# Splitting a side computation over two neighbouring groups of a gated-delta attention stage

## The chip, the cores and the metric

The kernel runs on one core of a Trainium2 chip. The metric is the device time of one execution in microseconds (us); lower is better. Engines: TensorE (PE in the rows; PEld is its weight load), VectorE (DVE), ScalarE (ACT), GpSimd (POOL), and SyncE (SP), which issues the DMAs.

## What is computed

Two transformer layers in float32 on x of 4 x 256 tokens by 256 features. Each sub-block first makes a condition from a second input f, then multiplies it with a sigmoid of x:

```python
decay = exp(-exp(w)) * (0.5 + 0.5 * tf)
ek = exp(min(f, 30));  ekv = ek * f                # k and v are both f
nf, df = forward scans of a = a*decay + ekv and b = b*decay + ek
nb, db = the same scans, backward
euk = exp(min(u + f, 30))
base = sigmoid(r) * (nf + nb - ekv + euk*f) / max(df + db - ek + euk, 1e-8)
out = base * (0.8 + 0.2 * tf)

x = x + attn0(cond0(x, f));   x = x + ffn0(cond0b(x, f))   # gated delta rule; 64 experts
x = x + mixer1(cond1(x, f));  x = x + ffn1(cond1b(x, f))   # gated mixer; 8 experts
```

attn0 projects to q, k (16 heads) and v (32 heads), runs a causal convolution of 4 taps and a SiLU, and then a gated delta rule in chunks, each with the inverse of a unit triangular matrix, a normalisation of the output and an output projection. Everything in this document happens in attn0. All of cond0b but the sigmoid of x depends on f alone, so it can be computed while attn0 runs. That is the side computation: (128 channels) x (256 tokens of one sequence) is one slice, and there are 8 slices.

## The kernel before

attn0 is `delta_phase`. It loops over 8 groups g of 2 key heads and 4 value heads. Each group goes through five stages, and each engine has its program written out by hand in that order; semaphores tie them together.

1. Decay loop, 8 turns n. TensorE makes Gram products (`gram(g, n)`) and decay exponents (`decay(g, n)`), ScalarE their Exp (`decays`, L834 and L835), VectorE four products a turn into `m` (L1128, L1132). `gram(g, 1)` first waits until all 24 convolutions of the group's features are done. `gram(g, n)` waits for the products of turn n - 2. In the same loop TensorE projects the output of group g - 1 (L512), and after turn 5 ScalarE copies blocks (`take_blocks`, L846). After the loop VectorE adds two output parts to xT (L1048) and transposes the copied blocks into `mt` (L1149).
2. Inverse. VectorE inverts 32 x 32 blocks in 31 steps of two instructions (L1162, L1165), then transposes the result (L1173). TensorE meanwhile finishes the output of g - 1, projects z (L553), transposes v (L547) and starts the feature projections of group g + 1 (L475).
3. Merges. TensorE joins the blocks to inverses of 128 x 128: `below32` (L561) waits for VectorE's transpose L1173, then `merge32`, `below64`, `merge64`, with evictions by ScalarE (`negated` L924 and others) and VectorE. Between them TensorE computes the features of g + 1 as fillers and VectorE convolves them (`fill(n)`, three instructions at L1040 for each convolution). Group 7 has no fillers, as there is no group 8.
4. Solves and crosses, with the evictions of z.
5. Mix loop, 8 turns n. TensorE: `mix` (L605, L607), `rms` (L504), `project_v(p, n - 1)`. ScalarE: Square (L976), `root(n - 2)` (an Ln and an Exp, L856 and L858), `take_tap(8 + n - 1)` (L797), that is the first tap of convolution 8 + n - 1. VectorE: `normalize(n - 1)` (L1068) and `fill(8 + n)`. POOL adds and multiplies (L1255, L1260). `project_v(p, n)` waits for convolution 8 + n - 2.

`slice_part(k, u)` on VectorE (L1070 to L1110) makes slice k in 11 parts: part 0 two bounds of f (L1082, L1083); part 1 three products and differences (L1086 to L1088); parts 2, 3, 4 and 6 a scan each; part 5 two additions and 6 also a maximum; 7 and 8 an addition each; 9 the reciprocal's correction (two instructions); 10 the result (L1110). ScalarE makes the Exp of the slice after part 0 (`slice_exp_of`, L873) and the reciprocal by Ln and Exp after part 6 (`slice_rec_of`, L878, L880). The four temporaries, `spare`, lie in `mt`, which is free in the mix loop. In the kernel before, slice g is made wholly in group g: part 0 after turn 2 of the decay loop, the Exp after turn 4, parts 1 to 6 in turn 0 of the mix loop ahead of `fill(8)`, 7 and 8 in turn 1, 9 and 10 in turn 2. SP stores slice g - 1 in DRAM and loads slice g before it loads the features' weights `wf` of group g + 1.

Of the kernel before, what the change touches and what calls it, by code (L numbers as in the profile page):

```python
# [336 lines left out]
def delta_phase(nc, ctx, a, env, keep):  # L337
# [13 lines left out]
    def sb(name, shape, dt=F32):  # L351
# [59 lines left out]
    flat_m, flat_z, flat_zs, flat_mt = (m[:].rearrange("p n x -> p (n x)"), z[:].rearrange("p v t d -> p (v t d)"),  # L411
                                        zs[:].rearrange("p v t -> p (v t)"), mt[:].rearrange("p i c -> p (i c)"))
    spare = [flat_mt[:, i * T:(i + 1) * T] for i in range(4)]

    def load_features(sp, p):
        sp.dma_start(wf[:], a["wf"][ds(p, 1), :, :, :, :].rearrange("o p c f n -> (o p) c f n")).then_inc(wf_in, 16)
# [24 lines left out]
    def sync(sp):  # L441
        def load_slice(k):
            c, s = slice_of(k)
            sp.dma_start(gb[:, 0, :], a["fT"][c * P:(c + 1) * P, s]).then_inc(slice_in, 16)

        def store_slice(k):
            c, s = slice_of(k)
            sp.wait_ge(slice_done, k + 1)
            sp.dma_start(env["gate_dram"][:, c, s], gb[:, 1, :]).then_inc(gate_out, 16)

        def group(g, first, last):
            sp.wait_ge(sel_ready, g + 1)
            sp.dma_start(wz[:], a["wz"][ds(g, 1), :, :, :, :].rearrange("o p c f n -> (o p) c f n")).then_inc(wz_in, 16)
            if not first:
                store_slice(g - 1)
                load_slice(g)
            if not last:
                sp.wait_ge(conv0_ready, (g + 1) * NF * NH)
                load_features(sp, g + 1)

            sp.wait_ge(tr_ready, g * TURNS + 2)
            sp.dma_start(wo[:], a["wo"][ds(g, 1), :, :, :].rearrange("o p v n -> (o p) v n")).then_inc(wo_in, 16)

        front["sync"](sp)
        load_slice(0)
        groups(sp, group)
        store_slice(NG - 1)
        sp.wait_ge(gate_out, 16 * NG)
# [322 lines left out]
    def scalar(act):  # L791
# [78 lines left out]
        def slice_exp_of(k):  # L870

            act.wait_ge(slice_mu, k + 1)
            act.activation(gb[:, 1:3, :], gb[:, 1:3, :], ACT.Exp).then_inc(slice_exp, 1)  # L873

        def slice_rec_of(k):

            act.wait_ge(slice_den, k + 1)
            act.activation(gb[:, 2, :], spare[2], ACT.Ln).then_inc(slice_rec, 1)  # L878
            act.wait_ge(slice_rec, 2 * k + 1)
            act.activation(gb[:, 2, :], gb[:, 2, :], ACT.Exp, scale=-1.0).then_inc(slice_rec, 1)  # L880

        def group(g, first, last_group):
# [10 lines left out]
            for n in range(GK * B):  # L893
                decays(g, first, n)
                if first and 1 <= n < NU - 1:
                    own_tap(0, HF + n + 1)
                if n == 5:
                    take_blocks(g, 0, range(0, 4), 8)
                if n == 4:
                    slice_exp_of(g)  # L900
            take_blocks(g, 1, range(0, 2), 12)
            take_blocks(g, 1, range(2, 4), 16)

# [35 lines left out]
                        -1.0).then_inc(evicted, 1)  # L939

            act.wait_ge(zeroed, 2)
            for v in range(GV):
                negated(v)
            take_tap(2)
# [11 lines left out]
            negated64(2)  # L956
            take_silu(2)
            negated64(3)
            take_tap(6)
            take_silu(3)  # L960
            for v in range(GV):
# [12 lines left out]
            for n in range(NU):  # L974
                act.wait_ge(mix_full, g * NU + n + 1)
                act.activation(sq[:, n % 3, :], banks[2 + n % 4][:], ACT.Square).then_inc(sq_ready, 1)  # L976
                if n >= 2:
                    root(g, first, n - 2)
                if n >= 1:
                    take_tap(HF + n - 1)  # L980
                if n < 2:
                    take_silu(6 + n)
                if n == 1:
                    act.preload_act_table_set("natural_log_exp_and_others")
                if not last_group:
                    if n == 0:
                        square_k(p, 0)
                    if n == 1:
                        root_k(p, 0)
                if n == 1:  # L990
                    slice_rec_of(g)
                if not last_group:
                    if n == 1:
                        square_k(p, 1)
                    if n == 2:
                        root_k(p, 1)
# [27 lines left out]
    def vector(dve):  # L1024
# [42 lines left out]
            r = rs[:, n % 3, :]  # L1067
            dve.scalar_tensor_tensor(r, banks[2 + n % 4][:], norm_w[:, 0:1], r, ALU.mult, ALU.mult).then_inc(og_ready, 1)  # L1068

        def slice_part(k, u):  # L1070

            c, b = k // B, k % B
            ekv, num, den, back = spare
            f, ek, own = gb[:, 0, :], gb[:, 1, :], gb[:, 2, :]
            dec = fac[:, 1, c, b:b + 1].to_broadcast([P, T])
            step = Chain(dve, slice_step, k * SLICE_STEPS)
            step.n = (0, 0, 3, 4, 5, 6, 8, 9, 10, 11, 13)[u]
            if u == 0:
                dve.wait_ge(slice_in, 16 * (k + 1))
                if k:  # L1080
                    dve.wait_ge(gate_out, 16 * k)
                dve.tensor_scalar(ek, f, CAP, None, ALU.min)  # L1082
                dve.tensor_scalar(own, f, wu[:, NGATES + 1, c:c + 1], CAP, ALU.add, ALU.min).then_inc(slice_mu, 1)  # L1083
            elif u == 1:
                dve.wait_ge(slice_exp, k + 1)
                step.issue(dve.tensor_tensor(ekv, ek, f, ALU.mult))  # L1086
                step(dve.tensor_tensor(own, own, ek, ALU.subtract))
                step(dve.tensor_tensor(f, own, f, ALU.mult))  # L1088
            elif u == 2:
                step(dve.tensor_tensor_scan(den, dec, ek, 0.0, ALU.mult, ALU.add))  # L1090
            elif u == 3:
                step(dve.tensor_tensor_scan(num, dec, ekv, 0.0, ALU.mult, ALU.add))
            elif u == 4:
                step(dve.tensor_tensor_scan(back[:, ::-1], dec, ek[:, ::-1], 0.0, ALU.mult, ALU.add))
            elif u == 5:
                step(dve.tensor_tensor(den, den, back, ALU.add))
                step(dve.tensor_tensor(den, den, own, ALU.add))
            elif u == 6:
                dve.tensor_scalar(den, den, 1e-8, None, ALU.max).then_inc(slice_den, 1)
                step(dve.tensor_tensor_scan(back[:, ::-1], dec, ekv[:, ::-1], 0.0, ALU.mult, ALU.add))  # L1100
            elif u == 7:
                step(dve.tensor_tensor(num, num, back, ALU.add))
            elif u == 8:
                step(dve.tensor_tensor(num, num, f, ALU.add))
            elif u == 9:
                dve.wait_ge(slice_rec, 2 * k + 2)
                step(dve.tensor_tensor(ekv, den, own, ALU.mult))
                step(dve.scalar_tensor_tensor(ekv, ekv, 2.0, own, ALU.subtract, ALU.mult))
            else:
                dve.scalar_tensor_tensor(ek, num, tout[:, b:b + 1], ekv, ALU.mult, ALU.mult).then_inc(slice_done, 1)  # L1110

        def group(g, first, last_group):
# [7 lines left out]
            for n in range(GK * B):  # L1120
# [16 lines left out]
                if first:  # L1137
                    if 1 <= n < NU - 1:
                        convolve(0, HF + n + 1)
                if n == 2:  # L1140
                    slice_part(g, 0)

            if first:
                take_taps(1)
            if not first:
                add_output(g - 1, 0, 4)
                add_output(g - 1, 1, 5)
            dve.wait_ge(blocks_ready, (g + 1) * BLOCKS)
            dve.transpose(mt[:].rearrange("p j i -> p i j"), blocks.rearrange("p n i -> p i n")).then_inc(mt_ready, 1)  # L1149

            dve.wait_ge(inv_set, g + 1)
# [16 lines left out]
            def fill(n):  # L1168
                if not last_group:
                    convolve(p, n)  # L1170
# [17 lines left out]
            def merged64(v):  # L1188
# [2 lines left out]
                dve.tensor_copy(pT[0:64, v * TT:(v + 1) * TT, 64:P],  # L1191
                                banks[2 + v][0:64, :].rearrange("p (k c) -> p k c", k=TT)).then_inc(x_ready, 1)

            dve.wait_ge(zeroed, 2)
            fill(0)
            last_block(0)
            last_block(1)
            fill(1)
            last_block(2)
            last_block(3)  # L1200
            fill(2)
            fill(3)
            merged64(0)
            fill(4)
            for v in (1, 2, 3):
                merged64(v)
            fill(5)
            fill(6)
            for v in range(GV):
                dve.wait_ge(cross_full, g * GV + v + 1)  # L1210
                dve.tensor_tensor(z[:, v, 1::2, :], z[:, v, 1::2, :], banks[2 + v][:].rearrange("p (s d) -> p s d", s=B),
                                  ALU.subtract).then_inc(crossed, 1)
            fill(7)


            for n in range(NU):
                if n == 1 and not last_group:
                    take_heads(p)
                for u in ((1, 2, 3, 4, 5, 6), (7, 8), (9, 10))[n] if n < 3 else ():
                    slice_part(g, u)  # L1220
                if n >= 1:
                    normalize(g, n - 1)
                fill(HF + n)
            if not last_group:
                scale_heads(p)

# [771 lines left out]
```

## Time and profile before

| | us |
|---|---|
| median of 3 runs | 1609.67 |
| the 3 runs | 1600.51 to 1610.05 |
| the profiled execution | 1610.05 |
| its span in the trace | 1608.2 |

| engine | busy us | share |
|---|---|---|
| TensorE | 1466.8 | 91% |
| VectorE | 1164.7 | 72% |
| ScalarE | 781.7 | 49% |
| GpSimd | 379.8 | 24% |

The front of the kernel ends at some 94 us, the 8 groups reach to about 1103 us, and the rest is the other three sub-blocks. Within the groups TensorE is busy for nearly all of the time, so what counts is where it stands, for whom, and at which granted clock it runs.

### The profile page before, as it was taken

How to read it: one execution, taken by the hardware profiler on the slowest of the kernel's cores; microseconds unless marked ns; L12 is line 12 of the kernel's file. 1: busy time of each engine (PE TensorE's matmuls, PEld its weight loads, DVE VectorE, ACT ScalarE, POOL GpSimd, SP SyncE). 2: the span in 40 equal slices, each digit the busy share in tenths (PEclk: the TensorE clock that was granted, in tenths of full speed). 3: DMA queues.
4: the chain of work that ended last, by engine and by line, in shares of the span. 5: the costliest groups of instructions: out<-in, count | busy, mean ns of one | idle time of the engine just before them, and what ended most of it. 6: DMA issues, size and time to landing. Idle time of an engine off the chain costs nothing. (4 is left out here: it accounts for less than half of the span.)

```text
span 1608.2 us, 23051 instructions
## 1 busy us (share of the span) xinstructions
PE 1466.8 (91%) x8504; PEld 828.0 (51%) x8504; DVE 1164.7 (72%) x2117; ACT 781.7 (49%) x1631; POOL 379.8 (24%) x339
## 2 busy tenths in 40 slices
PE   0587999999999999999999999897899999798998
PEld 0353575575575575475475475474344444344333
DVE  7879588888888888888888888853787877413111
ACT  4347367667667667766766766752211121111111
POOL 4030141131132122123113113131233333001222
PEclk9889699999999999999999999898999999998999
DMA  3000000000000000000000000002111110100011
GB/s 98 0 14 26 15 21 27 16 20 27 15 21 27 15 20 27 15 21 27 14 18 30 15 14 7 14 5 91 33 35 46 47 45 30 66 0 28 28 41 40
DMA packets 17822, 44.08 MB, mean 27 GB/s; under 512 B 3875, under 2 KB 9147, under 8 KB 16699
## 3 DMA queue, kind: packets, MB, share of 16 engines
q1 hardware_dynamic: 17722, 42.74, 8.1%
q8 instruction: 65, 1.06, 0.3%
q14 instruction: 35, 0.28, 0.1%
HBM read 40.63 MB, written 2.10 MB: 27 GB/s over the span
## 5 line engine op out<-in xcount | busy, mean ns | idle before, releaser
L1040 DVE SCALAR_TENSOR_TENSOR conv<-bank,taps,conv 128x510 f32<-128x510 f32 (+2 forms) x384 | 283.9, 743 | 35.3 <-ACT conv L797 25.4
L475 PE MATMUL bank<-rT,wf 128*128 128x512 f32 x512 | 265.2, 635 | 46.1 <-DVE rT L240 46.0
L1534 ACT ACTIVATE ffn_relu<-bank 128x512 f32<-128x512 f32 x100 | 59.7, 597 | 300.3 <-PE bank L1673 300.3
L1692 PE MATMUL bank<-ffn_weighted,ffn_chunk 128*128 128x512 f32 x400 | 190.7, 600 | 1.8 <-DVE ffn_weighted L1651 1.8
L1673 PE MATMUL bank<-rT,ffn_chunk 128*128 128x512 f32 x400 | 191.8, 604 | 0.0
L1651 DVE TENSOR_TENSOR ffn_weighted<-ffn_relu,bank 128x512 f32<-128x512 f32 x96 | 65.8, 687 | 146.3 <-POOL ffn_relu L1505 135.0
L1505 POOL TENSOR_TENSOR ffn_relu<-ffn_relu 128x512 f32<-128x512 f32 x96 | 107.3, 1118 | 249.1 <-ACT ffn_relu L1534 249.1
L475 PEld LDWEIGHTS bank<-rT,wf 128*128 128x128 f32 x512 | 92.8, 198 | 127.9 <-issue 123.0
L1255 POOL TENSOR_TENSOR sq<-sq,qsq 128x512 f32<-128x512 f32 x64 | 82.8, 1294 | 279.8 <-ACT sq L976 278.2
L1673 PEld LDWEIGHTS bank<-rT,ffn_chunk 128*128 128x128 f32 x400 | 77.4, 194 | 96.5 <-issue 96.4
L512 PE MATMUL bank<-zs,wo 128*128 128x512 f32 x256 | 120.8, 603 | 0.0
L553 PE MATMUL bank<-rT,wz 128*128 128x512 f32 x256 | 113.4, 601 | 7.4 <-DVE m L1132 6.6
L1692 PEld LDWEIGHTS bank<-ffn_weighted,ffn_chunk 128*128 128x128 f32 x400 | 73.3, 189 | 82.8 <-issue 73.6
L797 ACT ACTIVATE conv<-bank,taps 128x512 f32<-128x512 f32 x128 | 88.3, 710 | 53.9 <-PE bank L475 53.5
L1276 POOL COPY t<-tmp 32x1024 f32<-32x1024 f32 x16 | 16.5, 1030 | 406.8 <-DVE tmp L1173 406.3
L1260 POOL TENSOR_TENSOR zs<-zs,rs 128x512 f32<-128x512 f32 x64 | 81.7, 1277 | 80.8 <-DVE rs L1068 80.8
L1165 DVE TENSOR_TENSOR rs<-rs,tmp 128x31 f32<-128x31 f32 (+15 forms) x248 | 85.1, 343 | 8.5
L1162 DVE TENSOR_TENSOR tmp<-mt,rs 128x31 f32<-128x31 f32 (+15 forms) x248 | 84.7, 342 | 8.8
L553 PEld LDWEIGHTS bank<-rT,wz 128*128 128x128 f32 x256 | 49.3, 193 | 69.8 <-issue 67.9
L605 PE MATMUL bank<-m,z 128*128 128x256 f32 x256 | 77.8, 386 | 2.6 <-DVE rs L1068 2.5
L522 PE MATMUL bank<-feat 128*128 128x512 f32 x128 | 69.1, 622 | 5.5 <-DVE conv L1040 5.4
L504 PE MATMUL bank<-sq,ones 128*128 128x512 f32 x128 | 66.3, 600 | 1.8 <-POOL sq L1255 1.8
(272 smaller groups left out, 2724.9 us busy)
## 6 DMA issues: line engine op xcount, KB each, us to landing
ffn_chunk<-in_L_chunks_dram SPq DMA_DIRECT2D x25, 512.0 KB
wf<-in_wf_dram SPq DMA_DIRECT2D x8, 1024.0 KB, 4.9
wz<-in_wz_dram SPq DMA_DIRECT2D x8, 512.0 KB, 3.3
wo<-in_wo_dram SPq DMA_DIRECT2D x8, 512.0 KB, 3.4
ffn_spread<-in_L_spread_dram SPq DMA_DIRECT2D x33, 40.0 KB
m<-in_fT_dram SPq DMA_DIRECT2D x2, 512.0 KB, 5.7
xT<-in_xT_dram SPq DMA_DIRECT2D x1, 1024.0 KB, 10.1
slice<-in_fT_dram SPq DMA_DIRECT2D x8, 128.0 KB, 3.1
```

Source lines behind the costliest of these rows:

```text
L475: ins = pe.matmul(banks[bank_of(p, n)][:], wf[:, c, n // NH, :], rT[:, c, halves(n % NH)], start=(c == 0), stop=(c == CT - 1))
L512: ins = pe.matmul(banks[b][:], wo[:, v, c * P:(c + 1) * P], zs[:, v, halves(h)], start=(v == 0), stop=(v == GV - 1))
L553: last = pe.matmul(banks[n % 4][:], wz[:, c, v, :], rT[:, c, halves(h)], start=(c == 0), stop=(c == CT - 1))
L797: act.activation(conv[:, n % HF, :], banks[bank_of(p, n)][:], ACT.Copy, scale=taps[:, n // NH, KS - 1:KS]).then_inc(conv0_ready, 1)
L1040: dve.scalar_tensor_tensor(acc[:, :, k:], src[:, :, 0:T - k], taps[:, n // NH, KS - 1 - k:KS - k], acc[:, :, k:], ALU.mult, ALU.add).then_inc(
L1162: dve.tensor_tensor(t, mt[:, j, j + 1:].unsqueeze(2).to_broadcast([P, n, j + 1]), inv[:, j, 0:j + 1].unsqueeze(1).to_broadcast([P, n, j + ...
L1165: dve.tensor_tensor(below, below, t, ALU.subtract).then_inc(inv_step, 1)
L1255: pool.tensor_tensor(out, out, qsq[:, n // 4, halves(n % NH)], ALU.add).then_inc(sum_ready, 1)
L1260: pool.tensor_tensor(out, out, rs[:, n % 3, :], ALU.mult).then_inc(gated, 1)
L1505: pool.tensor_tensor(h2[:, slot, :], hr[:, slot, :], hr[:, slot, :], ALU.mult).then_inc(square_done, 1)
L1673: last = pe.matmul(banks[h][:], chunk[:, slot, c, t * P:(t + 1) * P], rT[:, c, halves(h)], start=(c == 0), stop=(c == CT - 1))
L1692: last = pe.matmul(banks[4 + 2 * c + h][:], chunk[:, slot, CT + t, c * P:(c + 1) * P], hw[:, u, :], start=start, stop=stop, skip_group_che ...
```

## The change

`slice_part` and `slice_rec_of` take their temporaries as an argument. In groups 0 to 6 a slice is now spread over two groups: parts 0, 1 and 2 go into turns 4, 6 and 7 of the mix loop (each after that turn's convolution), with the Exp in ScalarE's turn 5; parts 3 to 8 go into turns 0 to 5 of the next group's decay loop, the reciprocal after turn 6 there, and parts 9 and 10 behind that loop, ahead of the output additions. The whole of slice 7 lies in group 7 between the merges, with temporaries in `conv` instead of `mt`, since `conv` isn't used there, and ScalarE's table load moves ahead with it. On SP the load of `wf` moves ahead of the store and load of the slices.

```diff
+    spare_last = [conv[:, i, 0:T] for i in range(4)]
...
             sp.dma_start(wz[:], a["wz"][ds(g, 1), :, :, :, :].rearrange("o p c f n -> (o p) c f n")).then_inc(wz_in, 16)
+            if not last:
+                sp.wait_ge(conv0_ready, (g + 1) * NF * NH)
+                load_features(sp, g + 1)
             if not first:
                 store_slice(g - 1)
                 load_slice(g)
-            if not last:
-                sp.wait_ge(conv0_ready, (g + 1) * NF * NH)
-                load_features(sp, g + 1)
...
@@ scalar, decay loop @@
-                if n == 4:
-                    slice_exp_of(g)
+                if n == 6 and not first:
+                    slice_rec_of(g - 1, spare[2])
...
@@ scalar, merges @@
             act.wait_ge(zeroed, 2)
+            if last_group:
+                act.preload_act_table_set("natural_log_exp_and_others")
+                slice_exp_of(g)
             for v in range(GV):
                 negated(v)
...
             negated64(3)
+            if last_group:
+                slice_rec_of(g, spare_last[2])
...
@@ scalar, mix loop @@
-                if n == 1:
-                    act.preload_act_table_set("natural_log_exp_and_others")
                 if not last_group:
+                    if n == 1:
+                        act.preload_act_table_set("natural_log_exp_and_others")
+                    if n == 5:
+                        slice_exp_of(g)
...
-                if n == 1:
-                    slice_rec_of(g)
...
@@ vector, decay loop @@
-                if n == 2:
-                    slice_part(g, 0)
+                elif n < 6:
+                    slice_part(g - 1, 3 + n, spare)
 
             if first:
                 take_taps(1)
+            else:
+                slice_part(g - 1, 9, spare)
+                slice_part(g - 1, 10, spare)
+
             if not first:
                 add_output(g - 1, 0, 4)
                 add_output(g - 1, 1, 5)
             dve.wait_ge(blocks_ready, (g + 1) * BLOCKS)
+            if not first:
+                dve.wait_ge(slice_done, g)
...
@@ vector, merges and solves @@
+            def last_slice(*parts):
+                if last_group:
+                    for u in parts:
+                        slice_part(g, u, spare_last)
+
             dve.wait_ge(zeroed, 2)
+            last_slice(0)
             fill(0)
             last_block(0)
             last_block(1)
             fill(1)
+            last_slice(1)
             last_block(2)
             last_block(3)
+            last_slice(2, 3, 4)
             fill(2)
             fill(3)
             merged64(0)
+            last_slice(5, 6)
             fill(4)
             for v in (1, 2, 3):
                 merged64(v)
+            last_slice(7, 8)
...
             fill(7)
+            last_slice(9, 10)
...
@@ vector, mix loop @@
-                for u in ((1, 2, 3, 4, 5, 6), (7, 8), (9, 10))[n] if n < 3 else ():
-                    slice_part(g, u)
                 if n >= 1:
                     normalize(g, n - 1)
                 fill(HF + n)
+                if not last_group and n in (4, 6, 7):
+                    slice_part(g, (n - 4 + 1) // 2, spare)
```

## Rows read from the trace of the kernel before

**Rows 1.** Busy time by stretch: us, each engine's busy us (instructions), clock, DMA, GB/s

```profile
689.10:810.80 121.70, 118.94 (x898) 73.66 (x898) 104.97 (x191) 83.29 (x183) 27.75 (x24) 1.00 0.06 21
```

**Rows 2.** Timeline, end of a mix loop: start, us, instructions, idle before and whom for

```profile
727.04 0.69 ACT L797 ACTIVATE conv<-bank,taps 128x512 f32<-128x512 f32 x1 [0.37 <-PE bank L475]
727.76 2.31 DVE L1040 SCALAR_TENSOR_TENSOR conv<-bank,taps,conv 128x510 f32<-128x510 f32 x3 [0.31 <-ACT conv L797]
728.29 0.60 ACT L976 ACTIVATE sq<-bank 128x512 f32<-128x512 f32 x1 [0.56 <-PE bank L607]
...
735.41 1.88 PE L475 MATMUL bank<-rT,wf 128*128 128x512 f32 x4
...
738.42 2.30 DVE L1040 SCALAR_TENSOR_TENSOR conv<-bank,taps,conv 128x510 f32<-128x510 f32 x3
...
740.78 1.12 PE L522 MATMUL bank<-feat 128*128 128x512 f32 x2 [0.78 <-DVE conv L1040]
740.86 0.75 DVE L1068 SCALAR_TENSOR_TENSOR rs<-bank,norm_w,rs 128x512 f32<-128x512 f32 x1
741.52 0.74 DVE L1128 SCALAR_TENSOR_TENSOR m<-bank,ccol,tmp 128x512 f32<-128x512 f32 x1
```

**Rows 3.** Timeline of TensorE: first below32 and first mix matmul, groups 0, 5, 7

```profile
164.49 1.20 PE L561 MATMUL bank<-tmp,m 32*32 32x32 f32 x64 [2.42 <-DVE tmp L1173]
209.95 0.60 PE L605 MATMUL bank<-m,z 128*128 128x256 f32 x2
792.73 1.20 PE L561 MATMUL bank<-tmp,m 32*32 32x32 f32 x64 [0.88 <-DVE tmp L1173]
826.05 0.60 PE L605 MATMUL bank<-m,z 128*128 128x256 f32 x2
1038.47 3.46 PE L561 MATMUL bank<-tmp,m 32*32 32x32 f32 x122 [5.20 <-DVE tmp L1173]
```

**Rows 4.** Busy time by stretch, group 0 after its wait at below32; columns as in rows 1

```profile
166.80:193.40 26.60, 26.60 (x337) 14.83 (x336) 10.72 (x17) 9.39 (x20) 4.06 (x4) 0.50 0.07 22
```

**Rows 5.** Instructions on the slice's tile: count, least/median/most ns, first and last start

```profile
L1082 DVE TENSOR_SCALAR slice<-slice x8: 282/283/285, 115.3 to 994.4; 128x256 f32<-128x256 f32 x8
L1083 DVE TENSOR_SCALAR slice<-slice,wu x8: 345/347/348, 115.5 to 994.6; 128x256 f32<-128x256 f32 x8
L873 ACT ACTIVATE slice<-slice x8: 621/644/646, 119.4 to 998.2; 128x512 f32<-128x512 f32 x8
L1094 DVE TENSOR_TENSOR_SCAN mt<-fac,slice x8: 691/1801/1809, 212.2 to 1064.4; 128x256 f32<-128x256 f32 x8
L1097 DVE TENSOR_TENSOR mt<-mt,slice x8: 424/1377/1379, 214.5 to 1065.6; 128x256 f32<-128x256 f32 x8
L1110 DVE SCALAR_TENSOR_TENSOR slice<-mt,tout x8: 484/484/1370, 226.1 to 1074.4; 128x256 f32<-128x256 f32 x8
```

**Rows 6.** Timeline of ScalarE and VectorE, end of the decay loop, same group

```profile
755.22 2.56 ACT L846 ACTIVATE sq<-m 32x512 f32<-32x512 f32 x4
758.64 0.75 DVE L1128 SCALAR_TENSOR_TENSOR m<-bank,ccol,tmp 128x512 f32<-128x512 f32 x1 [1.63 <-ACT tmp L835]
762.46 0.47 DVE L1132 SCALAR_TENSOR_TENSOR m<-bank,ccol,qsq 128x256 f32<-128x256 f32 x1
...
764.73 1.96 DVE L1149 STREAM_TRANSPOSE mt<-sq 128x1024 f32<-128x1024 f32 x1 [0.60 <-ACT sq L846]
```

**Rows 7.** Waits from 746 to 764 us: us in total, times, longest us

```profile
DVE m L1128 <- ACT tmp L835: 2.9, 3, 1.6
...
DVE m L1128 <- ACT qsq L835: 0.6, 1, 0.6
```

**Rows 8.** Timeline of group 7: ScalarE's first eviction; TensorE in the mix loop

```profile
1039.63 0.38 ACT L924 ACTIVATE mt<-bank 128x256 f32<-128x256 f32 x1 [2.94 <-PE bank L561]
...
1072.70 0.70 PE L605 MATMUL bank<-m,z 128*128 128x256 f32 x2 [1.10 <-DVE rs L1068]
...
1076.53 0.70 PE L605 MATMUL bank<-m,z 128*128 128x256 f32 x2 [1.39 <-DVE rs L1068]
```

More of the change, by code:

```diff
@@ L873, in slice_exp_of, with slice_rec_of @@
             act.activation(gb[:, 1:3, :], gb[:, 1:3, :], ACT.Exp).then_inc(slice_exp, 1)
-        def slice_rec_of(k):
+        def slice_rec_of(k, den):
             act.wait_ge(slice_den, k + 1)
-            act.activation(gb[:, 2, :], spare[2], ACT.Ln).then_inc(slice_rec, 1)
+            act.activation(gb[:, 2, :], den, ACT.Ln).then_inc(slice_rec, 1)
             act.wait_ge(slice_rec, 2 * k + 1)
@@ L989, in group @@
                         root_k(p, 0)
-                if n == 1:
-                    slice_rec_of(g)
-                if not last_group:
-                    if n == 1:
                         square_k(p, 1)
@@ L1068, in normalize, with slice_part @@
             dve.scalar_tensor_tensor(r, banks[2 + n % 4][:], norm_w[:, 0:1], r, ALU.mult, ALU.mult).then_inc(og_ready, 1)
-        def slice_part(k, u):
+        def slice_part(k, u, room):
             c, b = k // B, k % B
-            ekv, num, den, back = spare
+            ekv, num, den, back = room
             f, ek, own = gb[:, 0, :], gb[:, 1, :], gb[:, 2, :]
```

## The prediction, made before the changed kernel ran

> **What bounds the kernel now.** I read three views. First the busy time by stretch. In one period of an inner group (689.1 to 810.8 us) TensorE is busy 118.94 of 121.7 us at clock 1.00, VectorE 104.97, ScalarE 83.29 [rows 1]. So TensorE sets the pace, and whatever relieves another engine can give back at most the 2.8 us of a period in which TensorE stands. Second, the timeline at the end of the mix loop and the start of the decay loop [rows 2]: `gram(g, 1)` stands 0.78 us for the last convolution. Third, the timeline of the inverse [rows 3]: the first `below32` matmul stands 0.88 us for the transpose that VectorE makes after the 62 instructions of the inverse. The two marks to watch are therefore the last convolution (turn 7 of the mix loop) and the moment at which VectorE reaches the inverse. The change has to be judged by where it puts VectorE's instructions against them.
>
> Why the inverse matters more than its wait: in group 0 the same matmul stood 2.42 us instead of 0.88 [rows 3], and 2.3 us later the clock granted to TensorE fell to 0.50, for 26.6 us [rows 4]. That is the 1.2 GHz level. From this matmul to the first mix matmul group 0 took 209.95 - 164.49 = 45.5 us; an inner group, at full clock, takes 826.05 - 792.73 = 33.3 [rows 3]. One fall costs 12.1 us. Group 7, which has no fillers before it, stands 5.20 us there in any case.
>
> **What leaves the mix loop's first turns.** Parts 1 to 10 of the slice leave turns 0 to 2. Their durations there are swollen: the scan of part 4 has 1.80 us at its median and 0.69 at its least, the addition of part 5 1.38 and 0.42 [rows 5]. Two rows alone are 2.1 us of swelling. The Trainium skill (GPSIMD Engine Reference, Specifications) says that POOL shares its SBUF interfaces with VectorE, which contends with VectorE instructions that have two SBUF inputs; the trace agrees, 0.42 against 1.38. By that rule the instructions would be short again in the decay loop, where POOL has little to do. I count what leaves as nothing on the path: turns 4 to 7 already run at TensorE's pace, with VectorE idle 0.31 us before the convolution of turn 4 [rows 2], so VectorE has caught up before the end of the loop. What hides this is the stretch of turns 3 to 5; if it were a loss rather than a gain, it would cost nothing either.
>
> **What arrives in turns 4 to 7 (groups 0 to 6).** ScalarE takes tap 12 in its own turn 5 (727.04) and then, in program order, `slice_exp_of`. This waits for part 0, which VectorE issues only after its convolution 12 (727.76, 2.31 us) and which takes 0.28 + 0.35 us: ready at 730.7. The Exp takes 0.64, so the Square of turn 6 starts at 731.4 instead of 728.29: 3.1 us late [rows 2, 5]. Behind it in ScalarE's queue are root(4) and tap 13, three instructions of about the 0.69 of tap 12, which with the Square's 0.60 end at about 734.05; convolution 13 ends at 736.4, and `project_v(7)`, which ran at 735.41, waits for it: TensorE loses 1.0 us. The Trainium skill (TensorE: Matmul & The Clock Gate, Architectural detail) calls ScalarE's and VectorE's queues strict first in, first out. By it the whole 3.1 us stands behind the Exp; if later work could pass, none would. The trace can't show this wait before the change.
>
> VectorE goes on: normalize(5), 0.66 us from start to next start, to 737.1, convolution 14 to 739.4, then part 1, three instructions of 0.42, to 740.65; normalize(6) to 741.3, convolution 15 to 743.6, where it ended at 740.72. So `gram(g+1, 1)` starts at 743.7 instead of 740.78: 3.0 us late, and as TensorE came 1.0 later, its stand grows from 0.8 to 2.7 us. Part 2 (a scan, 0.69) puts the first product of the decay loop at 745.2 instead of 741.52: 3.7 us late [rows 2, 5].
>
> **The decay loop (groups 1 to 7).** From 741.52 to 762.93 VectorE took 21.4 us, of which it stood 2.9 + 0.6 for ScalarE's Exps, and 0.63 was part 0, now gone [rows 6, 7]; 17.3 us is the eight turns' own. Added: part 3 0.69, part 4 0.69, part 5 0.85, part 6 0.98, parts 7 and 8 0.42 each: 4.05 us. The stands absorb most of it, but not all: before turn 6 ScalarE copies blocks for 2.56 us, which made VectorE stand 1.63; of this about 1.0 stays, as both are late. Sum 17.3 + 4.05 + 1.0 = 22.3, less 0.4 of overlap: 21.9. The last product ends at 767.1, 4.2 late. `slice_rec_of` in turn 6 adds 0.8 us to ScalarE ahead of the Exps of turn 7; VectorE is then still at turn 6, which hides it.
>
> Parts 9 and 10 (0.42 + 0.42 + 0.48) stand before the two output additions. The 0.60 us that VectorE stood there for the blocks [rows 6] absorbs part; the transpose comes 0.8 later again: 4.2 + 0.8 = 5.0 to 5.1 us later in a group. TensorE leaves the decay loop 4.3 later, so the wait at `below32` grows from 0.9 to about 1.7 us.
>
> Queues: on SP the load of `wf` is now ahead of the store, which costs nothing; the store waits for part 10 and has only the load of the next slice (needed 60 us later) and of `wo` (which waits for the inverse anyhow) behind it.
>
> **Group 0 and group 7.** Group 0 loses part 0 in a loop that VectorE paces: -0.6 us. In group 7 slice 7 lies in the merges. ScalarE now waits for part 0 and an Exp (0.55 + 0.64) before `negated(0)`, which ran at 1039.63 while the second transpose still ran to 1040.7; merge32 comes some 0.8 us later [rows 8]. The other parts fall where VectorE waits for TensorE. The mix loop gets rid of its slice: TensorE stood 1.10 and 1.39 us for normalize(0) and (1) [rows 8]; I take 2.4 us of gain. Together -2.2.
>
> **The sum.** 7 x 5.1 - 2.2 = +33.5 us with the clock held: 1610.05 + 33.5 = 1644. The profiled execution lies 0.4 us above the median, 1609.67. The bounds of this: below, only what has no cover, part 1, part 2 and the 0.8 before the inverse, 2.7 us a group, 7 x 2.7 - 2.2 = +17 (1627); above, the clock also falls in the wait for the last convolution, which grows to 2.7 us, more than the 2.42 that made it fall in group 0. TensorE stands in the decay loop anyhow, as it then waits for VectorE's products, so I put only half of those 3 us on the path: 1.5 us a group, +10 (1654).
>
> Then the clock at the inverse. Waits of 0.9 us in six groups did not bring it down, one of 2.42 did. 1.7 lies midway. I take it to fall in four of the six groups 1 to 6 (group 7 has fallen already): + 4 x 12.1 = 48. 1644 + 48 = 1692; I say 1690.
>
> **Rivals.**
> *B, late but warm.* The chain comes 5 us late and the clock holds in all inner groups: 1644, to 1654 with the decay loop's share. For it: all six inner waits of 0.88 held the clock, and only one fall was seen, at 2.42. Against: 1.7 is no nearer to the one than to the other, and a second, longer wait is added in the same period.
> *C, cold in every group.* 1644 + 6 x 12.1 = 1717, with the decay loop's 10 about 1727. It needs waits of 2 us or more, that is 0.5 us beyond my sum.
> *D, absorbed: not slower.* VectorE's stands take up all that arrives: 0.8 us a turn in turns 5 to 7, 3.5 in the decay loop, 0.6 before the transpose, some 6.5 us against 8.0 - 0.6 of new work. The place is convolution 15: if it ends less than 0.8 us later, TensorE stands no longer than before and only +0.3 us a group is left, with -2.2 at the end: about 1609. Faster by 1% needs that group 0's fall goes too (-12.1): 1597. Against it speak three 0.42 us instructions directly ahead of convolution 15, before which VectorE has no stand at all (its row at 738.42 names none) [rows 2].
> *E, the slice has been the brake*, and taking it out of turns 0 to 2 speeds the loop. Against it: no TensorE stand at all in that stretch; at most 2.8 us a group, 1590. I give it next to nothing.
>
> **Chances.** Forecast (falls in some groups, 1655 to 1710) 0.42; B 0.26; C 0.16; D 0.12; E and the fast end of D 0.04. From these: slower by over 1% (what a measurement of this kernel can tell) 0.86, within 1% 0.10, faster by over 1% 0.04. The range takes in B, the forecast and most of C: 1625 to 1728.
>
> **What would show it.** In the profile after: ScalarE's Exp of the slice waits some 3 us in the mix loop; `project_v(7)` stands 1 us; `gram(g, 1)` stands about 2.7 us for the convolution instead of 0.8; the first product and the transpose of a group come 3.7 and 5 us later in the group; `below32` stands 1.7 us; and the granted clock in the inverse's stretch of groups 1 to 6 reads 0.5 in most. Periods of about 128 us mean that the clock held, about 140 that it fell. I am wrong if `gram(g, 1)` stands no longer than before, and wrong on the clock if six inner periods are alike near 128.

## The result and the profile after

| | before | after |
|---|---|---|
| median | 1609.86 us | 1670.47 us |
| runs | 1600.51 to 1611.84 | 1659.79 to 1673.19 |
| span of the profiled execution | 1608.2 | 1668.8 |
| mean granted clock of TensorE | 0.965 | 0.934 |

The ratio is 1.0316, with a 95% interval of 1.0253 to 1.0378: the changed kernel is 3% slower. The ratio leaves out executions in the slow state, those well above the kernel's fastest (1644 us, among the further executions below), and so it is lower than the 1.038 of the two medians. The page of the kernel after opens like this (busy time by engine, then the granted clock in 40 slices):

```profile
PE 1516.6 (91%) x8504; PEld 850.2 (51%) x8504; DVE 1128.2 (68%) x2117; ACT 775.9 (46%) x1631; POOL 378.4 (23%) x339
PEclk9888799699999889999969999979799999898999
```

VectorE is busy 36.5 us less (1164.7 to 1128.2) for the same 2117 instructions. The slice's own 136 instructions make 30.4 us of it (94.1 to 63.6): in the kernel before, the long ones ran beside an instruction of POOL, and in their new places nearly all are short. TensorE is busy 50 us more for the same 8504 matmuls: part of them ran at half clock. So the relief was real, and nothing on the path used it.

**The end of a mix loop**, timeline, the group whose first mix matmul is at 741.06; these rows answer to [rows 2] and [rows 6]:

```profile
764.88 0.69 ACT L798 ACTIVATE conv<-bank,taps 128x512 f32<-128x512 f32 x1 [0.37 <-PE bank L476]
768.41 0.63 ACT L874 ACTIVATE slice<-slice 128x512 f32<-128x512 f32 x1 [2.84 <-DVE slice L1087]
770.67 0.67 ACT L798 ACTIVATE conv<-bank,taps 128x512 f32<-128x512 f32 x1
...
770.79 0.75 DVE L1072 SCALAR_TENSOR_TENSOR rs<-bank,norm_w,rs 128x512 f32<-128x512 f32 x1 [2.42 <-ACT rs L859]
...
778.47 2.30 DVE L1044 SCALAR_TENSOR_TENSOR conv<-bank,taps,conv 128x510 f32<-128x510 f32 x3
780.69 0.68 DVE L1094 TENSOR_TENSOR_SCAN mt<-fac,slice 128x256 f32<-128x256 f32 x1
782.30 0.74 DVE L1132 SCALAR_TENSOR_TENSOR m<-bank,ccol,tmp 128x512 f32<-128x512 f32 x1
...
800.16 0.75 DVE L1132 SCALAR_TENSOR_TENSOR m<-bank,ccol,tmp 128x512 f32<-128x512 f32 x1 [0.98 <-ACT tmp L836]
...
806.88 1.99 DVE L1159 STREAM_TRANSPOSE mt<-sq 128x1024 f32<-128x1024 f32 x1
```

TensorE in the same stretch:

```profile
773.82 1.98 PE L476 MATMUL bank<-rT,wf 128*128 128x512 f32 x4 [0.41 <-DVE conv L1044]
...
780.82 1.12 PE L523 MATMUL bank<-feat 128*128 128x512 f32 x2 [2.31 <-DVE conv L1044]
```

The first mix matmul of the same group in the kernel before:

```profile
703.22 0.60 PE L605 MATMUL bank<-m,z 128*128 128x256 f32 x2
```

Read it from the top. ScalarE stands 2.84 us for part 0 before the Exp; VectorE then stands 2.42 us for ScalarE's root, `project_v(7)` stands 0.41, and `gram(g, 1)` 2.31 instead of 0.78. From the group's first mix matmul, the first product comes at 41.24 us; in the kernel before it came at 38.30 (741.52 - 703.22). The transpose of the blocks comes at 65.82 against 61.51. So the group is 2.9 us late at the first product and 4.3 at the transpose, and VectorE no longer stands 0.60 us before it. No engine waits for the DMA of `wf` in the kernel after, so the new order of the loads on SP shows no cost.

**The inverse's wait and the clock.** Timeline of TensorE, the first `below32` and the first mix matmul of two groups, as in [rows 3]:

```profile
302.48 1.20 PE L562 MATMUL bank<-tmp,m 32*32 32x32 f32 x64 [1.55 <-DVE tmp L1183]
347.93 0.60 PE L606 MATMUL bank<-m,z 128*128 128x256 f32 x2
...
707.74 1.20 PE L562 MATMUL bank<-tmp,m 32*32 32x32 f32 x64 [1.34 <-DVE tmp L1183]
741.06 0.60 PE L606 MATMUL bank<-m,z 128*128 128x256 f32 x2
```

Busy time by stretch between these two marks, groups 0 to 6 (columns as in [rows 1]; the clock is the third number from the end):

```profile
163.20:208.60 45.40, 45.40 (x566) 30.54 (x567) 25.87 (x37) 18.07 (x35) 6.19 (x6) 0.70 0.04 13
302.50:347.90 45.40, 45.40 (x566) 30.63 (x567) 26.46 (x38) 18.07 (x35) 6.19 (x6) 0.70 0.04 13
441.60:474.90 33.30, 33.28 (x566) 24.65 (x567) 26.53 (x38) 18.07 (x35) 6.19 (x6) 1.00 0.06 18
568.80:614.20 45.40, 45.40 (x566) 30.59 (x567) 26.45 (x38) 18.07 (x35) 6.19 (x6) 0.70 0.04 13
707.70:741.00 33.30, 33.26 (x566) 24.64 (x567) 26.55 (x38) 18.07 (x35) 6.19 (x6) 1.00 0.06 18
834.90:880.30 45.40, 45.40 (x566) 30.66 (x567) 26.48 (x38) 18.07 (x35) 6.19 (x6) 0.70 0.04 13
973.80:1007.10 33.30, 33.29 (x566) 24.65 (x567) 26.50 (x38) 18.07 (x35) 6.19 (x6) 1.00 0.05 18
```

The same 566 matmuls take 33.3 us at clock 1.00 and 45.4 at 0.70 on average. Groups 1, 3 and 5 fell, after waits of 1.55, 1.51 and 1.51 us; groups 2, 4 and 6 held, after 1.49, 1.34 and 1.27. The clock also fell for some 3 us in the decay loops of groups 1, 3, 5 and 7. So the inner groups that fell at the inverse are just those that had fallen in their decay loop before, and theirs are the longer waits. This is group 5:

```profile
776.00:782.00 6.00, 3.69 (x17) 2.08 (x16) 5.83 (x12) 3.26 (x7) 1.27 (x1) 0.99 0.48 175
782.00:785.00 3.00, 3.00 (x12) 1.94 (x12) 3.00 (x6) 1.36 (x4) 2.22 (x2) 0.50 0.00 0
```

**Where the 60.6 us of span are.** From the mix loop of group 0 to that of group 6: 798.5 us after (1007.14 - 208.62), 739.0 before (948.94 - 209.95), so +59.5: three falls of 12.1 make 36.4, and the other 23.1 are 3.9 us in each of six periods. To group 7's `below32` +4.6, its merges +1.1 (27.09 against 26.01), its mix loop to the last output addition -2.3 (34.74 against 37.05), group 0 -1.3, and -1.0 elsewhere. Neither group 0's -1.3 nor the +1.1 of the merges is clear of what traces differ by: 1.0 us of the first is there before the decay loop begins (TensorE's stand ahead of it ends at 96.9 us before and at 95.9 after), and the merges of group 7 took 27.07 us in a run that has none of the slice in them ("Parts 1 to 10 left out of the kernel before", below).

Further executions of the kernel after show the falls as steps: 1644 and 1648 us at a mean clock of 0.953, 1658 to 1661 at 0.942, most at 1669 to 1673 at 0.935, two at 1682 and 1683 at 0.926. The steps are 11 to 14 us, about one fall each; as only one execution is profiled, this is read from size and mean clock alone. The lowest two lie below the 1655 us with which the forecast's own case begins.

### The profile page after: what moved, and what is told of

Same layout as the page of the kernel before. It is cut to its first block and busy times, and to the rows that moved or that the text cites. A ratio compares the mean times of both kernels' runs of the same rounds, so it can differ in the third digit from the quotient of the medians.

```text
span 1668.8 us, 23052 instructions
## 1 busy us (share of the span) xinstructions
PE 1516.6 (91%) x8504; PEld 850.2 (51%) x8504; DVE 1128.2 (68%) x2117; ACT 775.9 (46%) x1631; POOL 378.4 (23%) x339
## 5 line engine op out<-in xcount | busy, mean ns | idle before, releaser
L476 PE MATMUL bank<-rT,wf 128*128 128x512 f32 x512 | 289.4, 684 | 47.2 <-DVE rT L240 44.1
L476 PEld LDWEIGHTS bank<-rT,wf 128*128 128x128 f32 x512 | 97.4, 210 | 132.7 <-issue 116.5
L1072 DVE SCALAR_TENSOR_TENSOR rs<-bank,norm_w,rs 128x512 f32<-128x512 f32 x64 | 48.0, 750 | 75.0 <-ACT rs L859 74.7
```

Source lines behind the costliest of these rows:

```text
L476: ins = pe.matmul(banks[bank_of(p, n)][:], wf[:, c, n // NH, :], rT[:, c, halves(n % NH)], start=(c == 0), stop=(c == CT - 1))
```

## The experiments

Theory 1 is that of the prediction: what arrives late at convolution 15, at the first product and at the inverse sits on the path, and the longer wait brings the clock down. Its rivals are that only the parts in the decay loop count, that the slice had been a brake in turns 0 to 2, and that something other than the wait brings the clock down.

### The Exp one turn later

```diff
-                    if n == 5:
+                    if n == 6:
                         slice_exp_of(g)
```

> The changed kernel with the Exp of the slice one turn later on ScalarE (turn 6 instead of 5), so that part 0 is done when it comes. Theory 1 (the late pieces add up on the path of convolution 15 and of the first product): ScalarE's 2.84 us stand before the Exp and project_v(7)'s 0.41 us stand go, convolution 15 keeps only part 1 ahead of it, gram(g, 1) stands 0.78 + 1.25 = 2.0 us instead of 2.31, and a period at full clock falls by about 1 us from 127.0 to 126.0; 7 us in all if the clock falls as often. Theory 2 (only the parts in the decay loop count): the period stays 127.0.

Measured: 1625.12 us median (1614.48 to 1627.83), ratio 1.0084 (1.0054 to 1.0114). ScalarE's waits for part 0 are one, in group 7, where the kernel after has eight of 24.0 us in all. `gram(g, 1)` and one `below32` in the timeline of TensorE:

```profile
753.11 1.13 PE L523 MATMUL bank<-feat 128*128 128x512 f32 x2 [2.03 <-DVE conv L1044]
...
933.02 1.20 PE L562 MATMUL bank<-tmp,m 32*32 32x32 f32 x64 [1.52 <-DVE tmp L1183]
966.70 0.60 PE L606 MATMUL bank<-m,z 128*128 128x256 f32 x2
```

The stand is 2.03 us, as worked out, and the inner periods are 125.8 to 126.6 us, 1 us shorter. But the run is 45 us shorter, not 7: in none of the groups 1 to 6 did the clock fall at the inverse, and no execution of it (at most 1628 us) comes near the shortest of the kernel after (1644). One line of ScalarE's program carries three quarters of the loss, 7 us of it directly and three falls. The waits at `below32` are 1.29 to 1.53 us: four are at most 1.35, but 1.53 in group 2 and 1.52 in group 6 are as long as two that were followed by a fall in the kernel after (1.51). So the length of this wait alone doesn't decide.

### Part 1 behind convolution 15

```diff
-                if not last_group and n in (4, 6, 7):
-                    slice_part(g, (n - 4 + 1) // 2, spare)
+                if not last_group and n == 4:
+                    slice_part(g, 0, spare)
+                if not last_group and n == 7:
+                    slice_part(g, 1, spare)
+                    slice_part(g, 2, spare)
```

> The changed kernel with part 1 behind convolution 15 instead of ahead of it (parts 1 and 2 both in turn 7). Theory 1: gram(g, 1) stands 2.31 - 1.25 = 1.1 us, but the first product comes when it came, as the same instructions stand ahead of it, so the period at full clock stays 127.0 and the wait at below32 stays 1.5 us; the falls of the clock in the decay loop (3 us each in four groups) go. Theory 2: the same period; so this run tells only whether the stand of gram(g, 1) itself costs anything. If it does, the period is 1.2 us shorter.

Measured: 1665.58 us median (1642.82 to 1671.77), ratio 1.0278 (1.0192 to 1.0365). Who TensorE waited for (total, times, longest), the two rows that concern `gram`:

```profile
PE bank L523 <- DVE m L1136: 13.5, 7, 1.9
...
PE bank L523 <- DVE conv L1044: 7.4, 7, 1.1
```

The stand of `gram(g, 1)` is 1.1 us, as worked out, and in its place `gram(g, 2)` stands 1.9 us for VectorE's products. The shortest period is still 126.9 us (757.54 - 630.68 between the first Gram products): the stand itself cost nothing, the late first product does. One part of the expectation missed: the falls in the decay loop didn't go. They came in groups 1, 2, 3, 5, 6 and 7, now behind the stand of `gram(g, 2)`, and the warm periods with one are 128.5 and 129.6 us long. The stretch behind that stand in group 6 (columns as in [rows 1]):

```profile
906.90:910.10 3.20, 3.20 (x13) 2.19 (x12) 3.01 (x7) 1.36 (x4) 0.00 (x0) 0.50 0.00 0
```

And the clock at the inverse, three times `below32` with the first mix matmul after it:

```profile
163.57 1.20 PE L562 MATMUL bank<-tmp,m 32*32 32x32 f32 x64 [2.41 <-DVE tmp L1183]
196.89 0.60 PE L606 MATMUL bank<-m,z 128*128 128x256 f32 x2
...
561.52 1.20 PE L562 MATMUL bank<-tmp,m 32*32 32x32 f32 x64 [1.58 <-DVE tmp L1183]
595.24 0.60 PE L606 MATMUL bank<-m,z 128*128 128x256 f32 x2
...
816.90 1.20 PE L562 MATMUL bank<-tmp,m 32*32 32x32 f32 x64 [1.56 <-DVE tmp L1183]
862.39 0.60 PE L606 MATMUL bank<-m,z 128*128 128x256 f32 x2
```

After 1.58 us it held, after 1.56 it fell, and after 2.41 us in group 0 it held, where [rows 3] show a fall after 2.42. The groups that fell at the inverse are 2, 5 and 6, all with a fall in their decay loop; groups 1 and 3 had one too (waits of 1.56 and 1.58 us) and held. In these profiles waits of 1.5 us and more are followed by a fall in some groups, not in all.

### Both edits

> Both edits: the Exp in turn 6 and parts 1 and 2 behind convolution 15. Theory 1: convolution 15 and gram(g, 1) are as in the kernel before (stand 0.8 us), the first product comes 1.25 + 0.69 = 1.9 us later than before, the period at full clock is 126.0 us against 122.9 before and 127.0 after. Theory 2: 127.0.

Measured: 1626.23 us median (1625.33 to 1634.99), ratio 1.0122 (1.0083 to 1.016). The stand for the last convolution:

```profile
750.37 1.13 PE L523 MATMUL bank<-feat 128*128 128x512 f32 x2 [0.78 <-DVE conv L1044]
```

It is back at 0.78 us, and yet the period is 125.9 us, the same as with the Exp alone, while `gram(g, 2)` stands 1.9 us. Where part 1 stands against convolution 15 makes no difference. What is left is that parts 1 and 2 stand ahead of the first product, 1.9 us as worked out; no run takes these two out alone.

### Parts 3 to 10 left out

```diff
-                elif n < 6:
-                    slice_part(g - 1, 3 + n, spare)
...
-                slice_part(g - 1, 9, spare)
-                slice_part(g - 1, 10, spare)
...
-                if n == 6 and not first:
-                    slice_rec_of(g - 1, spare[2])
...
```

In group 7 parts 3 to 10 and the reciprocal between the merges are left out as well.

> The changed kernel with parts 3 to 10 of all slices and the reciprocal left out (the gate is not computed), so that of the move only parts 0 to 2 and the Exp in turns 4 to 7 stay. Theory 1: gram(g, 1) stands 2.3 us and project_v(7) 0.4 as in the changed kernel, which is all that TensorE loses, as VectorE's stands in the decay loop now absorb the late first product: period at full clock 122.9 + 0.4 + 1.5 = 124.8, wait at below32 back at 0.9 us, no falls in groups 1 to 6: about 1610 + 13 - 2 = 1621. If the lateness comes from the decay parts alone: 122.9.

Measured in one execution: 1617.28 us, beside 1606.92 of the kernel before. The wait at `below32` is back at 0.90 to 0.95 us and no inner group fell there. `gram(g, 1)` in one group, and `below32` in another with its mix matmul:

```profile
489.13 2.08 PE L523 MATMUL bank<-feat 128*128 128x512 f32 x2 [2.31 <-DVE conv L1040]
...
668.62 1.20 PE L562 MATMUL bank<-tmp,m 32*32 32x32 f32 x64 [0.94 <-DVE tmp L1173]
701.94 0.60 PE L606 MATMUL bank<-m,z 128*128 128x256 f32 x2
```

The shortest period is 125.7 us, 0.9 more than worked out: TensorE's own lateness, 2.8 us, is not absorbed. So 2.8 of the 4 us of a warm period come from parts 0 to 2 and the Exp in the last turns of the mix loop, and 1.1 to 1.3 from the rest of the slice in the decay loop. The time itself came near the 1621 of the expectation partly by luck: from the mix loop of group 0 to that of group 6 the run is 20.8 us longer than the kernel before (759.8 against 739.0, the expectation had 13), and group 0, after a wait of 2.42 us, held its clock here, which is worth 12.1. The rival that the decay parts alone count falls: it wanted 122.9. The long matmul at 489.13 (2.08 us against 1.12) is a fall of the clock behind the 2.31 us stand; there too it came in some groups and not in others (group 2's, at 363.45, ran in 1.12). The decay loops of groups 1, 3, 5 and 6 had such a fall, and with waits of 0.9 us at `below32` none of them fell again: a fall in the decay loop doesn't bring one at the inverse by itself.

### Parts 1 to 10 left out of the kernel before

```diff
-                if n == 1:
-                    slice_rec_of(g)
...
-                for u in ((1, 2, 3, 4, 5, 6), (7, 8), (9, 10))[n] if n < 3 else ():
-                    slice_part(g, u)
```

> The kernel before with parts 1 to 10 of all slices and the reciprocal on ScalarE left out (part 0, the Exp, loads and stores stay), so the gate of the second sub-block is not computed. Theory 1 (in turns 0 to 2 the slice is hidden behind TensorE): inner periods stay 122.9 us, only group 7's mix loop gets 2.3 us shorter: 1607. Rival E (the slice was the brake): inner periods fall by up to 2.8 us.

Measured in one execution: 1607.21 us, beside 1606.92. Two first mix matmuls:

```profile
700.51 0.60 PE L605 MATMUL bank<-m,z 128*128 128x256 f32 x2
...
823.35 0.60 PE L605 MATMUL bank<-m,z 128*128 128x256 f32 x2
```

The period is 122.84 us without these parts, 122.83 with them (826.05 - 703.22). In groups 0 to 6 they cost nothing where they stood; there was nothing to gain by moving them. (Part 0 and the Exp stay in this run, so it says nothing of them.) Only group 7's mix loop is 2.2 us shorter. Its merges, in which nothing was changed, took 27.07 us, where the profile of the kernel before has 26.01; in both the clock is low in their first part, until some 15 and 12 us behind the first `below32`.

### Only group 7 changed

The kernel before, with `last_slice`, `slice_exp_of` and `slice_rec_of` in group 7 as in the change, and groups 0 to 6 untouched:

```diff
-                if n == 2:
-                    slice_part(g, 0)
+                if n == 2 and not last_group:
+                    slice_part(g, 0, spare)
...
-                for u in ((1, 2, 3, 4, 5, 6), (7, 8), (9, 10))[n] if n < 3 else ():
-                    slice_part(g, u)
+                for u in ((1, 2, 3, 4, 5, 6), (7, 8), (9, 10))[n] if n < 3 and not last_group else ():
+                    slice_part(g, u, spare)
```

> The kernel before with only group 7 as in the changed kernel: slice 7 between the merges, temporaries in conv, ScalarE's table load moved; groups 0 to 6 as before. Theory 1: the mix loop of group 7 is 2.3 us shorter (first mix matmul to last output addition 37.05 before, 34.74 after), the merges are 1.1 us longer (26.01 before, 27.09 after), sum -1.2 us: 1608. Theory 2 (the slice's early turns are the brake in group 7 and the merges have room): -2 us or more beyond that. Both are within what a run can tell, so the stages' lengths in the trace decide.

Measured: 1607.92 us median, ratio 0.9984 (0.9966 to 1.0002), which is not clear of no change. The stages, from their marks:

```profile
1036.08 2.15 PE L562 MATMUL bank<-tmp,m 32*32 32x32 f32 x73 [5.21 <-DVE tmp L1179]
1063.36 0.60 PE L606 MATMUL bank<-m,z 128*128 128x256 f32 x2
...
1098.08 0.69 DVE L1054 TENSOR_TENSOR xT<-xT,bank 128x512 f32<-128x512 f32 x1 [2.74 <-PE bank L513]
```

Merges 27.28 us (before 26.01), mix loop 34.72 (before 37.05): -1.1 together. The 2.3 us of the mix loop are the part of the change that works. The longer merges are not shown to be the slice's: without any slice work in them they took 27.07 us.

### Unread matmuls in the wait

To take the stand away without making VectorE faster, TensorE gets matmuls whose result nobody reads, into a bank that is free:

```diff
             filler(2, 0)
+            pe.wait_ge(z_ready, g * NU + 5)
+            for _ in range(5 if first else 13 if last_group else 3):
+                pe.matmul(banks[2][:], ident[:], rT[:, 0, 0:HALF], start=True, stop=True)
             pe.wait_ge(tr_ready, g * TURNS + 1)
```

> The changed kernel with matmuls of 128x128 on 512 columns, whose result nobody reads, into a free bank ahead of TensorE's wait before below32: 5 in group 0, 3 in groups 1 to 6, 13 in group 7 (0.43 us each), so that they fill the waits of 2.38, 1.5 and 6.16 us without making TensorE later. Nothing of the computation is changed. Theory A (the stand ahead of below32 brings the clock down): the falls in groups 0, 1, 3 and 5 go, each worth 12.1 us: 1670 - 48 = 1622, and group 7 gains some 2 to 4 more; all inner periods alike at 127. Theory B (the small matmuls of the merges bring it down, whatever stood before them): falls as before, 1670.

Measured: 1632.22 us median (1630.9 to 1633.29), ratio 1.0142 (1.0117 to 1.0168).

```profile
162.70:196.00 33.30, 33.30 (x567) 24.65 (x567) 24.16 (x36) 18.09 (x35) 4.57 (x5) 1.00 0.05 18
290.80:324.20 33.40, 33.40 (x568) 24.71 (x568) 25.57 (x37) 18.09 (x35) 5.31 (x6) 1.00 0.06 19
```

No group from 0 to 6 fell. The expectation took such a matmul for 0.43 us; it has two records that start 0.43 us apart, so each costs 0.86 (three took 2.74 with the end of the last), and they overfilled the waits: about 128.1 us a period, and 5 us lost in group 7. With the numbers 2, 1 and 6 they fit:

> The changed kernel with 2, 1 and 6 unread matmuls (0.86 us each) ahead of the wait before below32 in group 0, groups 1 to 6 and group 7, so that they fit within the waits of 2.38, 1.5 and 6.16 us. The run with 5, 3 and 13 of them overfilled the waits: its inner periods were 128.1 us against 127.0. Theory A: no falls, inner periods 127.0, 1670 - 48 = 1622, and as group 7 is not held up by 5 us either, 1622 - 2. Theory B: the wait that is left, 0.65 us, is enough for a fall together with the small matmuls: falls remain.

Measured: 1624.26 us median (1622.76 to 1625.58), ratio 1.0087 (1.0067 to 1.0108). The wait in one group:

```profile
545.72 1.20 PE L562 MATMUL bank<-tmp,m 32*32 32x32 f32 x64 [0.70 <-DVE tmp L1186]
579.05 0.60 PE L606 MATMUL bank<-m,z 128*128 128x256 f32 x2
```

Periods are 126.9 to 127.6 us and no group from 0 to 6 fell, groups 3 and 4 neither, though their decay loops had a fall (at 492.5 and 618.7 us). The run is 46 us shorter than the kernel after, with VectorE as late as there. Of these, 36 are the three falls and belong to the 60.6 us of loss; 12 are group 0's fall, which the kernel before has as well. Theory B falls: the small matmuls are all still there.

### The same in the kernel before

> The kernel before with unread matmuls (two records and 0.86 us each, as the run with 3, 5 and 13 of them showed) ahead of the wait before below32: 2 in group 0 (wait 2.42), 5 in group 7 (wait 5.20), none in groups 1 to 6. Theory A (the stand brings the clock down): group 0's fall goes, 12.1 us, and the merges of group 7 run at full clock, some 2 us: 1610 - 14 = 1596. Theory B (something else in group 0 does it): 1610.

Measured: 1595.07 us median (1593.92 to 1597.06), ratio 0.9906 (0.9887 to 0.9926). Stretches between the two marks in groups 0 and 7:

```profile
162.90:196.90 34.00, 33.30 (x567) 24.79 (x568) 26.31 (x39) 18.07 (x35) 6.19 (x6) 1.00 0.06 18
1024.70:1052.20 27.50, 24.67 (x544) 24.19 (x545) 11.97 (x20) 11.07 (x23) 6.19 (x6) 0.81 0.07 21
```

Group 0 holds the clock and gives back its fall. Group 7 doesn't: with its wait down from 5.20 to 0.36 us the clock fell 3.9 us behind the first `below32`, within the merges, where in the kernel before it had fallen 1.7 us ahead of it. It was low for 10.2 us instead of 13.8, but the merges took 27.5 us, not less than the 26.0 before. That half of the expectation missed. That the 14 us in all came out is partly luck: in the two profiles the front, groups 1 to 6 and all behind group 7's merges, none of them touched by the edit, are 0.8 to 1.6 us shorter each.

### Group 7's slice and the unread matmuls

> The last two together: slice 7 between the merges, groups 0 to 6 as before, and the unread matmuls in groups 0 and 7. The effects should add up: 1596 - 1.2 = 1595, the shortest of all.

Measured: 1591.72 us median (1590.45 to 1594.23), ratio 0.9885 (0.9866 to 0.9905). It does the whole computation and is the shortest of all, 79 us below the kernel after. It is 3 us below the 1595 worked out, more than group 7's mix loop (-2.3 us) gives.

## Why the prediction was right, and where it missed

The time came out at 1670.5, within 1625 to 1728 and 20 us below the 1690 of the forecast; the forecast's own case (falls in some groups, 1655 to 1710) is what happened. The mechanism was right in where the slice arrives, who waits for it and that the clock falls at the inverse; the terms were too large, and the number of falls was a guess. By its steps:

- *Nothing to gain from what leaves turns 0 to 2*: shown. Without parts 1 to 10 the period is 122.84 us against 122.83. The scan of part 4 took 1.80 us there at its median [rows 5] and takes 0.68 in the decay loop, as the row below shows. The Trainium skill (GPSIMD Engine Reference, Specifications) has POOL share its SBUF interfaces with VectorE, with contention for instructions with two SBUF inputs, and by that the scan would be short again; the trace agrees with 0.68 us, and it was worth nothing.

```profile
L1098 DVE TENSOR_TENSOR_SCAN mt<-fac,slice x7: 677/680/680, 254.8 to 1053.3; 128x256 f32<-128x256 f32 x7
```

- *ScalarE's stand*: 2.84 us measured; the Exp was to come 3.7 us after convolution 12's tap began (from 727.04), it came 3.5 after. Nothing of ScalarE's later work ran in that stand. Shown as the cause of 1 us of each period by the run with the Exp in turn 6.
- *`project_v(7)` stands 1.0*: mis-sized, 0.41. The step that was mis-sized is "three instructions of about the 0.69": behind the Exp ScalarE had no waits any more and issued one every 0.5 to 0.7 us, so tap 13 began 2.3 us after the Exp, where the sum has 2.7.
- *`gram(g, 1)` stands 2.7*: 2.31, as the last convolution was 2.2 us late and not 3.0 (`gram(g, 1)` 39.76 us behind the first mix matmul, 37.56 before). *First product 3.7 late*: 2.9. *Transpose 5.0 to 5.1 late*: 4.3. *Wait at `below32` 1.7*: 1.27 to 1.55. *Period about 128*: 127.0. But for `project_v(7)` each term is about 15 to 30% too large; all have the right sign and place. The 1.0 us that VectorE was to stand before turn 6 of the decay loop is there, 0.98 (at 800.16 above).
- *The share of the two places*: the sum has 3.7 us from the tail of the mix loop and 1.3 to 1.4 from the decay loop's parts (5.0 to 5.1 less 3.7). The run without parts 3 to 10 gives the tail 2.8 us and them 1.1 to 1.3: the surplus is in the tail.
- *7 x 5.1*: measured 3.9 in six periods and 4.6 in the last, 28 us.
- *Falls in four of six groups at 12.1*: three, and 12.1 each, to 0.1 us. The size was read off a row and held. The number was a guess between two rows, and that it came near is luck: the waits were 1.27 to 1.55 us and not 1.7, other executions of the same kernel have about one fall or two fewer or one more, and a wait as long as 1.53 us held the clock in the run with the Exp in turn 6.
- *Group 7*: mix loop -2.3 (2.4 worked out), shown; merges +1.1 (0.8 worked out) and *group 0* -1.3 (0.6 worked out) are within what traces of the same instructions differ by, so neither term is shown.
- *Falls in the decay loop as an upper bound of 1.5 us a group*: they came, in four groups, at 0.3 us each (first Gram product to `below32`: 58.4 us with one, 58.1 without). TensorE was waiting for VectorE there anyhow. What the prediction didn't look for is that the three inner ones of these four are the groups whose wait at `below32` passes 1.5 us and in which the clock fell at the inverse.
- *Rival B* (late but warm) is what the run with the Exp in turn 6 and the one with fitting unread matmuls look like: 1625 and 1624, below the 1644 of B, as the delay is 4 us a group and not 5, and the second has no fall in group 0 either. *Rival D* (absorbed) falls with the 2.31 us stand and the period of 127.0; *rival E* with the run without parts 1 to 10.

## What to carry to other kernels

Work on an engine that is not the bottleneck costs nothing as long as it stands where that engine has time to catch up before the next instruction the bottleneck waits for. Before moving it, ask for each new place what is next in the same queue and who waits for that; an instruction that waits for another engine's later work (here an Exp, one turn too early) holds back everything behind it. And look at how near each wait on the TensorE path already is to one that cost the clock: here 1 us a group of lateness, removed by one turn's shift of one line, was worth 45 us, 7 directly and the rest in falls that no longer came.

## What was not expected

- Waits of the same length did and didn't bring the clock down: 1.56 us and 1.58 us did each of both in one execution, and 2.42 fell in the kernel before and held in the run without parts 3 to 10. Waits below 1.5 us before `below32` never did in groups 0 to 6 of all these profiles.
- Every fall at the inverse of groups 1 to 6, in all profiles, came in a group whose decay loop had a fall too. It isn't enough: with the wait filled, or at 0.9 us, such groups held. Whether it is needed beside the longer wait, or only makes the wait longer, no run tells apart, and what decides is left open.
- In group 7 of the kernel before the stand isn't what holds the clock low: filled up, the clock still fell, 3.9 us into the merges.
- The times of one kernel lie in steps of 11 to 14 us, which the mean clock tells apart.
